# Perceiver kernel, first cross attention: four score banks in the first softmax group, other order of the work around it, context rows interleaved by four

**Profile.** The page is one execution under the profiler, slowest core; times in us unless marked ns, Lnnn a source line. Parts: engine busy times, 40 slices in busy tenths (PEclk is TensorE's granted clock), DMA queues, the critical chain, the costliest instruction groups (busy, mean ns, idle before and its releaser), DMA issues.

```text
span 202.9 us, 5466 instructions
## 1 busy us (share of the span) xinstructions
PE 187.2 (92%) x2259; PEld 120.3 (59%) x2259; DVE 137.3 (68%) x376; ACT 97.8 (48%) x203; POOL 24.8 (12%) x36
## 2 busy tenths in 40 slices
PE   7998999966989899999999999999999999879994
PEld 2465755332648587466767676858577943444373
DVE  1588547866755559899898989898982224854921
ACT  3256205474443464267666656565657730201850
POOL 2080011847442100000000000000000001001000
PEclk9999999998799999999999999999999999999999
DMA  6999998095969567779936269930000000000000
GB/s 222 419 318 290 375 438 362 3 298 167 279 215 261 182 160 213 212 192 358 258 96 184 57 176 343 420 145 3 2 3 3 0 3 0 0 3 0 0 0 10
DMA packets 15288, 33.84 MB, mean 167 GB/s; under 512 B 2064, under 2 KB 8528, under 8 KB 14481
## 3 DMA queue, kind: packets, MB, share of 16 engines
q1 hardware_dynamic: 15120, 33.37, 51.3%
q10 hardware_dynamic: 144, 0.13, 0.3%
HBM read 28.64 MB, written 4.85 MB: 165 GB/s over the span
## 4 chain that ended last, share of the span: by engine, by line
PE 55%; DVE 29%; issue 10%; ACT 3%; POOL 1%; POOLq 0%; DVEq 0%; ACTq 0%
DVE mx L1285 11%; PE PS L709 9%; PE PS L693 8%; PE PS L666 6%; PE PS L405 5%; PE PS L445 4%; PE PS L440 4%; PE PS L499 3%; PE PS L843 2%; DVE cols L1069 2%; PE PS L487 1%; DVE bias_tiles L1029 1%; PE PS L725 1%; PE PS L596 1%; PE PS L617 1%
## 5 line engine op out<-in xcount | busy, mean ns | idle before, releaser
L957 ACT ACTIVATE f<-PS 128x512 f32<-128x512 f32 (+1 forms) x104 | 52.9, 575 | 31.8 <-PE PS L693 30.9
L1285 DVE TENSOR_REDUCE mx<-PS 128x1 f32<-128x512 f32 (+1 forms) x104 | 62.9, 652 | 7.3 <-PE PS L666 6.3
L405 PE MATMUL PS<-zeros 128*128 128x512 bf16 x92 | 27.8, 417 | 1.1 <-POOL ones_row L349 1.1
L709 PE MATMUL PS<-f,v_ones 128*17 128x128 f32 x784 | 27.5, 274 | 0.1
L709 PEld LDWEIGHTS PS<-f,v_ones 128*17 128x17 f32 x784 | 20.2, 97 | 4.8 <-issue 3.2
L693 PE MATMUL PS<-q_stacked,k_parts 99*128 99x128 bf16 x196 | 19.6, 219 | 1.2 <-DVE q_stacked L1265 0.9
L693 PE MATMUL PS<-q_stacked,ctxN 99*128 99x128 bf16 x196 | 19.7, 219 | 0.9 <-DVE q_stacked L1265 0.6
L666 PE MATMUL PS<-k_parts,q_stacked 96*128 96x512 bf16 (+1 forms) x52 | 18.8, 369 | 0.0
L337 POOL TENSOR_TENSOR rstd<-vareps,first_sb 64x1 f32<-64x1 f32 x6 | 3.3, 545 | 126.5 <-DVE vareps L385 126.5
L666 PE MATMUL PS<-ctxN,q_stacked 96*128 96x512 bf16 (+1 forms) x52 | 18.0, 369 | 0.6 <-DVE mx L1285 0.2
L693 PEld LDWEIGHTS PS<-q_stacked,ctxN 99*128 99x128 bf16 x196 | 13.4, 97 | 7.4 <-issue 2.7
(11 more groups left out here) (275 smaller groups left out, 259.9 us busy)
## 6 DMA issues: line engine op xcount, KB each, us to landing
f<-f_dram SPq DMA_DIRECT2D x2, 2048.0 KB, 13.6
ctxT<-ctx_t_dram SPq DMA_DIRECT2D x5, 512.0 KB, 6.8
ctxN<-ctx_n_dram SPq DMA_DIRECT2D x5, 512.0 KB, 7.3
ctxT<-up_dram SPq DMA_DIRECT2D x2, 1024.0 KB, 7.6
scratch<-down_dram SPq DMA_DIRECT2D x2, 1024.0 KB, 9.2
k_rows<-k_parts SPq DMA_DIRECT2D x3, 640.0 KB, 6.1
k_parts<-k_rows SPq DMA_DIRECT2D x12, 144.0 KB
k_rows<-k_parts SPq DMA_DIRECT2D x3, 512.0 KB, 6.1
```

What stands on the lines that cost most here:

```text
L405: pe.matmul(PS[:, bank, :], zeros[:, :], zeros[:, :].unsqueeze(1).to_broadcast([128, 4, 128]), start=True, stop=True)
L709: mm = pe.matmul(PS[32 * i:32 * i + 17, 6 + hp % 2, 0:128], VX[:, 4 * g + i, hp, :], Pr[:, k % PROB_SLOTS, i * 128:i * 128 + 128], start=( ...
L957: ac.activation(Pr[:, k % PROB_SLOTS, 0:w], PS[:, MAX_BANKS + k % ST_BANKS, 0:w], ACT.Exp).then_inc(ready("probs"), 1)
L1285: ve.tensor_reduce(mx1[:, b, n:n + 1], PS[:, k % MAX_BANKS, 0:w], X, ALU.max).then_inc(ready("part_max"), 1)
```

**Timings so far.**

| what | value |
|---|---|
| median of 3 runs (lowest to highest) | 204.93 us (204.54 to 205.8) |
| profiled execution, its own time | 204.71 us |
| span in the profile | 202.9 us |
| mean granted TensorE clock | 0.992 |
| busy: PE, DVE, ACT, POOL | 187.2, 137.3, 97.8, 24.8 us |
| chain that ended last, by engine | PE 55%, DVE 29%, issue 10%, ACT 3% |
| context rows, `ctxN<-ctx_n_dram` x5, 512 KB each | 7.3 us from issue to landing (median) |

**Computes.**

```python
# x: 64 x 128, ctx: 6272 x 128
x = x + xattn0(layernorm(x), ctx)          # the change acts here
#   Q = q @ Wq.T + bq;  K = ctx @ Wk.T + bk;  V = ctx @ Wv.T + bv
#   softmax(Q @ K.T / sqrt(128)) @ V
x = x + attn0(layernorm(x))
x = x + ffn0(layernorm(x))
x = x + xattn1(layernorm(x), ctx)          # 16 heads, with a relative bias
x = x + attn1(layernorm(x))
x = x + ffn1(layernorm(x))
```

**Change tried.**

`FIRST_STEPS` goes from 3 to 4. On TensorE, `fill("s2")` moves from ahead of all scores to behind the scores of step 3, and the turn of the maxima (`m0`) moves from behind the products of pass 3 to the head of pass 4. On VectorE, the maxima of the first group and their bias come ahead of the three key remainders, the bias takes three dependent operations and not four, and the later maxima are put between the evictions of turned probabilities. On ScalarE, the second casts of the key remainders (`middle_parts`) move behind the exponentials of the first group. The rows of a group of four tiles are interleaved, so that a partition reads four rows in a row (2 KB) and not one (512 B); the turns of the probabilities take every fourth column to match.

```diff
-FIRST_STEPS = 3
+FIRST_STEPS = 4
...
+            sp.dma_start(CN[:, 0:128], ctx_n[0:128, :]).then_inc(ready("ctxN_in0"), 16)
             for n, (a, b) in enumerate(ROW_PIECES):
-                sp.dma_start(CN[:, a * 128:b * 128].rearrange("p (t d) -> p t d", d=D),
-                             ctx_n[a * 128:b * 128, :].rearrange("(t p) d -> p t d", p=128)).then_inc(ready(f"ctxN_in{n}"), 16)
+                a = max(a, 1)
+                sp.dma_start(CN[:, a * 128:b * 128].rearrange("p (g c) -> p g c", c=4 * D),
+                             ctx_n[a * 128:b * 128, :].rearrange("(g p i) d -> p g (i d)", p=128, i=4)).then_inc(ready(f"ctxN_in{n}"), 16)
...
 # TensorE
-            fill("s2")
             pe.wait_ge(ready("qk0"), 2)
             for k in range(7):
+                if k == FIRST_STEPS:
+                    fill("s2")
...
-                        a = 128 + (k - 1) * 512 + i * 128
-                        mm = pe.transpose(PS[:, k, i * 128:i * 128 + 128], P0[:, a:a + 128], ident)
+                        a = 128 + (k - 1) * 512
+                        by_tile = P0[:, a:a + 512].rearrange("p (c i) -> p i c", i=4)
+                        mm = pe.transpose(PS[:, k, i * 128:i * 128 + 128], by_tile[:, i, :], ident)
...
             for k in range(8):
+                if k == FIRST_STEPS:
+                    pe.wait_ge(ready("m0"), 1)
+                    pe.transpose(PS[0:1, 7, 0:128], col[:, 8:9], ident).then_inc(ready("m0_row_ps"), 1)
                 if k < 7:
                     turn_probs(k)
                 if k >= 1:
                     probs_times_ctx(k - 1)
-                if k == 3:
-                    pe.wait_ge(ready("m0"), 1)
-                    pe.transpose(PS[0:1, 7, 0:128], col[:, 8:9], ident).then_inc(ready("m0_row_ps"), 1)
...
 # ScalarE
-                        middle_parts(i - 2 if slot == "b3" else i - 1)
+                        middle_parts(0 if slot[0] == "s" else i - 2 if slot == "b3" else i - 1)
...
-            middle_parts(3)
             for k in range(7):
+                if k == FIRST_STEPS:
+                    middle_parts(3)
...
 # VectorE
-            bias_parts(2)
...
-            for n in range(3):
-                fill(f"s{n}")
+            ve.wait_ge(ready("qk0"), 2)
+            ve.tensor_scalar(col[:, 1:2], col[:, 0:1], sc, None, ALU.mult).then_inc(chain, one())
...
-                ve.tensor_tensor(out=col[:, 2 + g:3 + g], in0=col[:, 6 + g:7 + g], in1=col[:, 0:1], op=ALU.add).then_inc(chain, one())
+                ve.tensor_scalar(col[:, 2 + g:3 + g], col[:, 6 + g:7 + g], col[:, 0:1], -sc, ALU.add, ALU.mult).then_inc(chain, one())
                 settle()
-                ve.tensor_scalar(col[:, 4 + g:5 + g], col[:, 2 + g:3 + g], -sc, None, ALU.mult).then_inc(chain, one())
-                settle()
-                ve.scalar_tensor_tensor(out=col[:, 18 + g:19 + g], in0=col[:, 0:1], scalar=sc, in1=col[:, 4 + g:5 + g], op0=ALU.mult,
-                                        op1=ALU.add).then_inc(ready("exp_bias0"), 1)
+                ve.tensor_tensor(out=col[:, 18 + g:19 + g], in0=col[:, 2 + g:3 + g], in1=col[:, 1:2], op=ALU.add)\
+                    .then_inc(ready("exp_bias0"), 1)
...
             exp_bias(0)
-            for k in range(FIRST_STEPS, 7):
-                first_maxima(k)
+            for n in range(3):
+                fill(f"s{n}")
             keep_turned(0)
             keep_turned(1)
+            first_maxima(4)
+            keep_turned(2)
+            first_maxima(5)
+            first_maxima(6)
             exp_bias(1)
             ve.tensor_reduce(col[:, 8:9], col[:, 10:17], X, ALU.max).then_inc(ready("m0"), 1)
-            keep_turned(2)
             keep_turned(3)
+            bias_parts(2)
```

More of the change, by code:

```diff
@@ L497, in probs_times_ctx @@
                         if first_tile == t or (k and first_tile == t - 1 + HALF_TILES):
-                            pe.wait_ge(ready(f"ctxN_in{n}"), 16)
+                            pe.wait_ge(ready(f"ctxN_in{n}"), 16 if n else 32)
                     mm = pe.matmul(PS[0:64, bank, 0:D], PT0[:, k % 3, i * 128:i * 128 + 64], CN[:, t * 128:t * 128 + 128],
@@ L1089, in keep_turned @@
                 ve.tensor_copy(PT0[:, k % 3, 0:w], PS[:, bank, 0:w]).then_inc(ready("pT0"), 1)
-            ve.wait_ge(ready("qk0"), 2)
             for k in range(FIRST_STEPS):
```

**After the run.** The edit cost 1.5% of the run time.

| | before | after |
|---|---|---|
| median | 204.94 us (4 runs, 204.54 to 205.8) | 207.66 us (4 runs, 206.82 to 209.16) |
| ratio to before, 95% interval | | 1.0151 (1.0107 to 1.0195) |
| profiled execution, its own time | 204.71 us | 209.16 us |
| span in the profile, mean granted clock | 202.9 us, 0.992 | 207.4 us, 0.982 |

The kernel became slower by 2.7 us. The profiled execution of the kernel after is its slowest; the other three took 207.66, 206.82 and 207.65 us at mean granted clocks of 0.992, 1.0 and 0.992.

What follows compares the result with a forecast made beforehand. The prediction took TensorE to bound the second part of the first cross attention. It added 0.7 us for the later first turn and 0.8 for stalls to 204.9, giving 206.4 us, range 204.7 to 208.0.

Steps and rivals of the forecast that it cites:

- TensorE bounds the stretch: First cross attention, second part: TensorE said to be busy 9.75 of 9.80 us from the first product to the end.
- the row load is waited for by nothing: DMA of the rows in the first cross attention: nothing there waits for it, so it gives nothing by itself.
- The bank released late: Scores of bank 4 wait for the first key remainder until 14.4 us; first turn 1.4 us later, 0.7 net.
- 0.68 us of idle time ahead of the first product: TensorE's wait for an eviction while VectorE is on maxima; claimed to go, cutting the 1.4 us delay to 0.7.
- The exponentials: First exponential on the first group of four banks, claimed to come earlier by half a microsecond or so.
- The stall ahead of pass 4: TensorE, from near 21.4, waits for VectorE's overall maximum near 22.0; the fifth exponential adds a little; about 0.8 us.
- The turns: Slow-side risk: turns of probabilities reading every fourth column could cost more than 0.16 us each; no chance of its own.
- Behind the products: Everything after the last product of the first cross attention: the sum gave it no term.

**Why the prediction was right in most of its mechanism and wrong in its sum.**

**Main cause.** The kernel got slower (204.94 to 207.66 us, ratio 1.0151) chiefly because the scores of banks 4 to 6 now wait for key remainders that VectorE takes up only behind the first group's maxima and bias. TensorE idles 1.07 us there, and its turns, which stand behind those scores in its list, start later with them. With the first two remainders alone put back ahead of the maxima, the stretch from the eviction of the score bias to the end of the products fell from 19.93 to 18.79 us, and the time to 206.32 us, against 204.91 for the kernel before in the same session. The other two costs are the late second group (0.64 us) and the turns of every fourth column (0.36 us). With all three undone the stretch was 17.66 us, against 17.71 in the kernel before, and the time 204.57 us. The stretch accounts for 2.22 of the 2.72 us; another half microsecond is lost behind it, and its cause is open.

**TensorE bounds the stretch, and the row load is waited for by nothing: right.** With the 2 KB packets and the strided turns alone in the kernel before, the load ran at 405 and not 309 GB/s from 10 to 23 us, and the products ended 0.36 us later.

**The bank released late: right, a little too small.** The forecast had scores of bank 4 at 14.4 us and the first turn at 17.0; the trace shows 14.60 and 17.32. That 0.68 us of idle time ahead of the first product would go was right. Counted from the eviction of the score bias, the first product came at 18.20 - 9.25 = 8.95 us and before at 17.15 - 9.16 = 7.99, so 0.96 us later where the sum had 0.7. The exponentials did start half a microsecond earlier, and that bought nothing, since the turns were held by TensorE's own order. The Trainium skill, "PSUM — Partial Sum Buffer", section "Engine vs sequencer instructions", says that matmuls start and complete in program order; the trace agrees, as the first probabilities were ready from 14.40 us on and their turn started at 17.32, behind the last scores.

**The stall ahead of pass 4 (the turns of the fifth bank): right in size, less so in what it is made of.** It was forecast at about 0.8 us, most of it a wait for the overall maximum, which VectorE would have near 22.0 us while TensorE arrives near 21.4. VectorE had it at 22.10, but TensorE, late by then, began its last product of the pass before only at 21.77, and most of its idle time was a wait for the fifth exponential (0.47 us). Putting the late maxima ahead of the evictions took the stall away and gave 0.64 us.

**The turns: the step that failed.** The sum kept them at their old price; that they read every fourth column was named only as a risk, without a time. Their weight loads took 209 and not 140 ns, 24 times, and a pass (the turns of one bank and the products of the bank before it) took 0.68 and not 0.58 us from its first turn to its first product. In the stretch that was 0.36 us, measured twice: by putting rows and turns back in the kernel after, and by interleaving them alone in the kernel before. From the first product to the fillers the kernel took 29.18 - 18.20 = 10.98 us and before 26.87 - 17.15 = 9.72, so 1.26 more, where the sum had the stall of 0.8 alone. With the 0.96 ahead of it the stretch lost 2.22 us where the sum had 1.5.

**Behind the products: a second term put at nothing.** The sum took all that follows the products as unchanged. But 2.72 us of the median less 2.22 leaves 0.5, which brought the outcome to slower by 1.5%, inside the stated range, where a change within 1% had been held likeliest. In the traces one part behind the products differs, the first feed-forward step. From the residual addition ahead of it to the one behind it, the windows of the kernel before, of the kernel after and of the kernel with all three parts undone show (the length is the first number behind the window, PEclk the third from the end):

```profile
47.48:65.28 17.80, 15.59 (x292) 10.61 (x292) 10.48 (x35) 7.38 (x16) 7.23 (x8) 0.90 0.78 222
```

```profile
49.79:69.72 19.93, 17.21 (x292) 11.33 (x293) 10.66 (x36) 7.27 (x16) 7.29 (x8) 0.83 0.78 232
```

```profile
47.19:63.79 16.60, 14.44 (x292) 10.19 (x292) 9.70 (x35) 7.37 (x16) 7.21 (x8) 1.00 0.70 203
```

What follows takes 137.63, 137.64 and 137.66 us. TensorE's granted clock fell from 1.0 to 0.5 (2.4 to 1.2 GHz) for 3.4 us at a time: once in the kernel before, from 49.7 us, twice in the profiled execution of the kernel after, from 53.3 and from 60.1 us, and not at all with the three parts undone. In the 10 us ahead of the step TensorE was busy for 7.82 us in all three. The slowest execution is thus the one with two falls; but the number of falls does not explain the median. At the same mean clock of 0.992 the kernel after took 207.65 and 207.66 us and the kernel before about 204.9; at 1.0 it was 206.82 us against 203.3 to 203.6. With a single fall the step did not always take the same time either: 17.37 us with rows and turns put back alone, 18.38 with the two remainders put back alone, 18.48 with the late maxima put ahead of the evictions alone. What lengthens it in the median execution of the kernel after, which has no trace, stays open.

**What to carry to other kernels.**

Before moving a small operation off the front of an engine's list, look for what it releases: here the subtraction was no input of the moved-up chain, but it freed a PSUM bank that TensorE needed next, and an engine that works in order passes such a wait on to all that stands behind it. Starting a consumer earlier (the exponentials) is worth nothing while the step behind it is held elsewhere. And when a load is made faster by another layout, price the new access pattern in every reader of that layout; a load that nobody waits for cannot pay for it.

**What the runs showed of the hardware.**

A weight load of 128 fp32 columns took 140 ns from neighbouring columns and 209 ns from every fourth one, in each of the four kernels with strided turns (209 ns every time). The Trainium skill, "SBUF — State Buffer", section "Door 1: The DMA port swizzle", states that SBUF has lines of 16 bytes and that each access that crosses to a new line pays a penalty. A step of four fp32 values is 16 bytes, so each element lies on a new line; the trace agrees with a price of 69 ns a load. The same passage gives four fp32 values as how far one can stride for free; at just that stride the loads measured here were slower. No run tried another stride, so that the lines are the reason is not shown.

A one-column addition on VectorE took 0.67 us in the kernel before, where others of its kind took 0.16. In the timeline of the kernel before it lies beside an operation of GpSimd on SBUF, and ended with it:

```profile
10.78 3.39 POOL L345 TENSOR_TENSOR k_parts<-bias_tiles,k_parts 128x512 bf16<-128x512 f32 x3 [5.25 <-ACT k_parts L885]
...
13.52 0.67 DVE L1077 TENSOR_TENSOR cols<-cols 128x1 f32<-128x1 f32 x1
```

In the kernel after, GpSimd starts only at 17.09 us, and the operation in its place, a `tensor_scalar`, took 0.21 us. The change did shorten the first bias by this, too, but to no use, since TensorE was waiting for something else. With the late maxima put ahead of the evictions alone the long addition is seen again: the last addition of the second bias took 1.15 us, from 19.53 to 20.68, beside a GpSimd operation that ran from 19.50 to 20.66. That GpSimd is the reason was not tried by itself.
